# Swin attention on eight cores: projections ahead of selectors and output projection, raw copy first on ScalarE

## The edit

In a step of TensorE the projection of queries and keys, or of values, stands ahead of the selector matmuls and of the output projection; before, it stood behind both. In a step of ScalarE the copy of the raw values product stands first; before, it stood behind probT, exp and, at the end of a pass, the squares of the next layer norm. The waits go with their instructions, and no instruction is added or dropped. Queries and selectors meet in steps 8, 12, 16 and 20 of a pass, values and output projection in steps 10, 14, 18, 22 and 26.

```diff
                             last.then_inc(sa["av"], 1)
+                        for s, project in ((queries_in(i), queries_of), (values_in(i), values_of)):
+                            if s is not None:
+                                if i >= 2:
+                                    pe.wait_ge(sa["tev"], at("tev", 2 * NI, 2 * (i - 2) + 1))
+                                elif i == 0:
+                                    pe.wait_ge(sa["qkev"], at("qkev", 2 * NW, 3))
+                                project(s)
                         s = behind(i, 2 * PAIR)
                         if s is not None:
                             pe.wait_ge(sa["rcp"], at("rcp", NW, s))
...
                             pe.wait_ge(sa["nrm"], at("nrm", NW, s))
                             pe.matmul(pair_bank(s)[:, 0:STRIP], tw[:, it, TW["p"]:TW["p"] + P], osb[:, :],
                                       start=True, stop=True).then_inc(sa["pj"], 1)
-                        for s, project in ((queries_in(i), queries_of), (values_in(i), values_of)):
-                            if s is not None:
-                                if i >= 2:
-                                    pe.wait_ge(sa["tev"], at("tev", 2 * NI, 2 * (i - 2) + 1))
-                                elif i == 0:
-                                    pe.wait_ge(sa["qkev"], at("qkev", 2 * NW, 3))
-                                project(s)
...
                     for i in range(SLOTS):
+                        s = behind(i, 2 * PAIR - 1)
+                        if s is not None:
+                            act.wait_ge(sa["av"], at("av", NI, PAIR * s + PAIR - 1))
+                            if s:
+                                act.wait_ge(sa["nrm"], at("nrm", NW, s - 1))
+                            act.activation(oraw[:, :], pair_bank(s)[:, 0:STRIP], ACT.Copy).then_inc(sa["oev"], 1)
                         g = i - 2
...
                             act.activation(strip_square(k), stream(k), ACT.Square).then_inc(s_sqa, 1)
-                        s = behind(i, 2 * PAIR - 1)
-                        if s is not None:
-                            act.wait_ge(sa["av"], at("av", NI, PAIR * s + PAIR - 1))
-                            if s:
-                                act.wait_ge(sa["nrm"], at("nrm", NW, s - 1))
-                            act.activation(oraw[:, :], pair_bank(s)[:, 0:STRIP], ACT.Copy).then_inc(sa["oev"], 1)
                         if queries_in(i) is not None:
```

## The computation

```python
qkv = (xw @ p['qkv_w'].T + p['qkv_b']).reshape(B_, N, 3, NH, HD).transpose(2, 0, 3, 1, 4)
q, k, v = (qkv[0], qkv[1], qkv[2])
attn = jnp.einsum('bhnd,bhmd->bhnm', q * SCALE, k)
attn = attn + p['rpb'][rpi].transpose(2, 0, 1)[None]
if shift > 0:
    ...
attn = jax.nn.softmax(attn, axis=-1)
o = jnp.einsum('bhnm,bhmd->bhnd', attn, v).transpose(0, 2, 1, 3).reshape(B_, N, C)
o = o @ p['proj_w'].T + p['proj_b']
```

## Baseline

| what | before |
|---|---|
| median of 3 runs | 879.76 us (878.76 to 879.9) |
| the profiled execution's own time | 878.13 us |
| its span on the slowest core (core 5) | 876.2 us |
| PE busy | 775.5 us (89%) |
| ACT busy | 564.1 us (64%) |
| DVE busy | 483.0 us (55%) |
| POOL busy | 281.3 us (32%) |
| mean granted TensorE clock, core 5 | 0.960 |
| square on ScalarE (L867) just ahead of the last strip's raw copy, first pass | 0.52 us, from 175.85 us on |
| reciprocal of the last strip (L929), first pass | from 176.79 us on |

### Its profile

How to read it: one execution, slowest core, us unless ns; L and a number is a source line. 1 busy time by engine, 2 the same in 40 slices (tenths; PEclk the granted TensorE clock), 3 DMA queues, 4 the chain that set the end, 5 groups by cost and what they waited for, 6 DMA issues and landing times.

```text
span 876.2 us, 22006 instructions; the slowest of 8 cores (869.5 to 876.2 us)
## 1 busy us (share of the span) xinstructions
PE 775.5 (89%) x8959; PEld 453.6 (52%) x8959; DVE 483.0 (55%) x819; ACT 564.1 (64%) x1092; POOL 281.3 (32%) x273
## 2 busy tenths in 40 slices
PE   5978888979788898997999899989989996999994
PEld 2536666633466665354844574476358433543442
DVE  5566566634665665357573674559165756353342
ACT  1466666667566665766777667776767776355662
POOL 4054444401444454021510060033006100254663
PEclk9979999979699999899999999999999999799998
DMA  4150000000000000001000000000000000546862
GB/s 93 10 192 18 17 18 16 3 0 1 15 18 17 18 13 2 1 1 50 2 1 1 1 2 0 1 2 1 1 1 1 1 1 1 106 108 122 156 140 50
DMA packets 31914, 26.29 MB, mean 30 GB/s; under 512 B 19829, under 2 KB 30453, under 8 KB 31654
## 3 DMA queue, kind: packets, MB, share of 16 engines
q1 hardware_dynamic: 31422, 24.78, 12.6%
q10 hardware_dynamic: 392, 0.09, 0.0%
HBM read 20.08 MB, written 1.81 MB: 25 GB/s over the span
## 4 chain that ended last, share of the span: by engine, by line
PE 73%; ACT 12%; DVE 7%; issue 5%; POOL 1%; DMA 1%; POOLq 0%; ACTq 0%; DVEq 0%; SPq 0%
PE psum L234 9%; PE psum L395 8%; PE psum L386 7%; PE psum L764 6%; PE psum L1656 5%; PE psum L1665 4%; PE psum L1230 3%; ACT prob L860 3%; PE psum L1241 3%; PE psum L1144 2%; ACT probT L853 2%; PE psum L746 2%; PE psum L1219 2%; PE psum L789 2%; PE psum L1361 2%
## 5 line engine op out<-in xcount | busy, mean ns | idle before, releaser
L943 POOL TENSOR_TENSOR ssb<-ssb,smax 128x784 f32<-128x784 f32 x64 | 96.1, 1502 | 122.5 <-DVE smax L918 122.5
L234 PE MATMUL psum<-KS,spread 128*128 128x396 f32 (+1 forms) x240 | 99.4, 539 | 8.0 <-ACT KS L247 2.8
L253 ACT ACTIVATE rs<-psum,rows 128x396 f32<-128x396 f32 (+1 forms) x128 | 74.5, 590 | 49.4 <-PE psum L234 45.4
L1723 ACT ACTIVATE hid<-psum,mv 128x396 f32<-128x396 f32 x128 | 65.3, 592 | 34.5 <-PE psum L1656 34.5
L853 ACT ACTIVATE probT<-psum 128x392 f32<-128x392 f32 x128 | 57.1, 495 | 45.5 <-PE psum L764 45.5
L764 PE MATMUL psum<-ident,prob 113*128 113x113 f32 x512 | 65.8, 274 | 21.9 <-issue 18.0
L1321 POOL TENSOR_TENSOR qs<-raw,qm 99x512 f32<-99x512 f32 x16 | 17.2, 1077 | 205.2 <-DVE qm L1291 205.2
L386 PE MATMUL psum<-XN,w1p 64*128 64x396 f32 (+1 forms) x384 | 75.8, 520 | 5.8 <-ACT hid L415 3.5
L1744 DVE SCALAR_TENSOR_TENSOR pos<-psum,mv,KS 128x396 f32<-128x396 f32 x64 | 40.0, 630 | 71.8 <-PE psum L1665 62.3
L415 ACT ACTIVATE hid<-psum,lv 128x396 f32<-128x396 f32 x128 | 63.4, 611 | 21.7 <-PE psum L386 21.7
L764 PEld LDWEIGHTS psum<-ident,prob 113*128 113x128 f32 x512 | 52.7, 147 | 43.7 <-issue 29.0
(11 more groups left out here) (215 smaller groups left out, 1535.1 us busy)
## 6 DMA issues: line engine op xcount, KB each, us to landing
KS<-moe_weights SPq DMA_DIRECT2D x128, 99.0 KB, 3.6
Y<-qk SPq DMA_DIRECT2D x224, 12.2 KB
lw<-in_lin_w SPq DMA_DIRECT2D x4, 512.0 KB, 8.6
pos<-in_positions SPq DMA_DIRECT2D x1, 1584.0 KB, 9.6
out<-raw SPq DMA_DIRECT2D x14, 99.0 KB
tw<-in_tok_w SPq DMA_DIRECT2D x2, 512.0 KB, 5.3
rel<-in_rpb_rev SPq DMA_DIRECT2D x49, 3.1 KB, 2.5
mw<-in_moe_w SPq DMA_DIRECT2D x1, 520.0 KB
```

The source lines that it names most:

```text
L234: pe.matmul(banks[var_banks[k % NV]][:, 0:width], spread[:, :], square_of(k), start=True, stop=True).then_inc(s_var, 1)
L253: act.activation(rs[:, (it * CH + k) % RS, 0:width], banks[var_banks[k % NV]][:, 0:width], ACT.Abs_reciprocal_sqrt, bias=eps).then_inc(s_r ...
L943: pool.tensor_tensor(ssb[:, i % 3, :, :], ssb[:, i % 3, :, :], smax[:, i % 3, :].unsqueeze(2).broadcast_to([P, U, WIN]), ALU.subtract).the ...
L1723: act.activation(hid[:, i % 8, :], banks[UP[i % 4]][:, 0:CW], ACT.Gelu, bias=mv[:, MV["f1"] + e:MV["f1"] + e + 1]).then_inc(sm["gelu"], 1)
```

## Expected

The TensorE-ScalarE chain, with 0.69 and 0.84 us holes per strip, was taken to bound the Swin passes. Gains of 2.8, 2.8 and 0.3 us make 5.9 a pass, 11.8 for two, taken as 11.5: 868.3 us, range 864.8 to 872.8.

## On the chip

The edit saved 1.5% of the run time.

The changed kernel takes 867.56 us (median of four runs), against 879.26 us for the kernel before (median of four). The ratio of the two is 0.9854, 95% interval 0.9823 to 0.9884, so it is 1.2 to 1.8% faster. The profiled run is the fastest of them, 864.11 us. Its slowest core has a mean granted clock of 0.958, that of the kernel before 0.960, so the clock has no part in the gain.

A forecast was written before the change was run, and what follows sets the result against it.

The forecast's parts named there:

- Queries ahead of the selectors: Swin passes, TensorE: queries are stored about 1.06 us earlier, closing the 0.69 us hole in 4 steps, 2.8 us a pass.
- The selectors' result can wait: TensorE steps with queries and selectors: the selectors' result is not needed for two steps, so issuing them later costs nothing.
- Values ahead of the output projection: TensorE: closes the 0.84 us hole; probT begins 0.3 us later, 0.56 us kept in 5 steps, 2.8 us a pass.
- The copy frees VectorE's reciprocal: VectorE: reciprocal freed about 2 us earlier by the moved raw copy; slack for the scores' chain, no time by itself.
- At the end of a pass the copy no longer stands behind a square: ScalarE, end of each pass: the raw copy no longer waits behind a 0.52 us square, gaining about 0.3 us.
- The maximum subtraction on GpSimd: GpSimd before exp: ends only some 0.2 us before exp would want it, so 11.5 us was taken instead of 11.8.
- The sum: Both Swin passes: 5.9 us gained a pass, 11.8 us for two, taken as 11.5 us.
- The way to a slower kernel: ScalarE: copy waits for value products or delays probT 0.49 us in 16 strips, holes move; about 888 us; slower 0.02.

## Afterwards

### Why the prediction was right

The main cause: TensorE waited, at the transposes, for ScalarE to store the queries (0.69 us) or the values (0.84 us) from the two PSUM banks that the transposes use as well. Issuing these projections before the selectors or the output projection makes the storing run beside that other matmul work, and both holes close. With TensorE's order changed and the raw copy left in its old place the kernel took 866.04 us (ratio 0.9852 to before, interval 0.9834 to 0.9871), the same as the whole change (0.9854). With the copy moved alone it took 878.49 us (0.9994, interval 0.9981 to 1.0008).

- **Queries ahead of the selectors close a 0.69 us hole in 4 steps of a pass, 2.8 us.** Right. The undisturbed steps went from 4.92 to 4.19 us, 0.73 each. The transposes' own first part fell from 0.59 to 0.55 us as well, which makes up the 0.04. With the queries moved alone the kernel took 872.45 us, 6.75 less, and the hole behind the values kept its 0.84 us.
- **The selectors' result can wait.** Right. They start one projection (0.86 us) later, and no step stretched for it.
- **Values ahead of the output projection close the 0.84 us hole, but the raw copy hands back 0.3 us of it, so that 0.56 is kept in 5 steps.** The mechanism was right, the copy's price was set too high: it delays probT by 0.12 us, and 0.3 was assumed. The step went from 5.07 to 4.21 us (0.86 less), and the step behind it from 2.40 to 2.52, so 0.74 us is kept. I had added whole recorded lengths on ScalarE, 0.59 us for the eviction and 0.49 for the copy. The starts in the timeline are only 0.49 and 0.37 us apart (117.87, 118.36, 118.73): neighbouring records overlap by 0.10 and 0.12 us. So probT began 0.82 us after the transposes' start (median over the cores) instead of 0.70. The Trainium skill, "Perfetto Trace Analysis", section "DVE / Act Engine Instruction (TENSOR_ADD, Activation, etc)", says that the record of a VectorE or ScalarE instruction runs until the write is acknowledged, while the next instruction may begin to fetch its data once the first has finished executing. The trace agrees, by those overlaps.
- **The copy frees VectorE's reciprocal about 2 us earlier, which is slack and no time.** The conclusion was right, the size was wrong. The copy itself starts 1.8 us earlier against the step's transposes (0.44 us behind their start instead of 2.23). The reciprocal starts only 0.7 us earlier (2.05 for 2.76), because VectorE is then still busy with the maximum. The slack is worth nothing: with the copy in its old place the step behind the values' step took 2.40 us, against 2.52 with the copy first.
- **At the end of a pass the copy no longer stands behind a square, 0.3 us.** Right, slightly small: 0.40 us in pass 1 and 0.43 in pass 2.
- **The maximum subtraction on GpSimd ends only about 0.2 us before exp would want it, so 11.5 instead of 11.8 us.** The margin was about right. In the steps that had 0.87 to 1.02 us of it before (median of the cores), 0.13 to 0.28 us are left in the changed kernel. No cost came of it: exp starts 0.38 us after the second half of probT starts, in the regular steps of both kernels, and it shows no idle time for GpSimd on the page after. The 0.3 us taken off had no cause.
- **The sum.** Undisturbed steps give 4 x 0.73 + 5 x 0.74 + 0.4 = 7.0 us a pass, 14.0 for two, against my 11.8. The passes and their ends gave 13.1 in the traces. The missing 0.9 us is almost all in pass 1: step 24, in which nothing was moved, grew from 3.56 to 3.92 us, the steps with values at 14, 18, 22 and 26 gained 0.68 to 0.83 us instead of 0.86, and the queries' step 20 gained 0.58 instead of 0.73. I had not counted these losses; the traces show pauses of TensorE there. That 868.3 us was forecast for 867.56 measured is partly luck: errors of opposite sign, the copy's price (1.8 us of gain too little over ten steps) and these pauses (0.9 us too much), nearly met. By the ratio, 0.9854, the new time is 866.4 us and the gain 12.8 us, against 11.5 forecast.
- **The way to a slower kernel, the copy delaying probT by its whole 0.49 us or waiting for the products, in all 16 strips.** It did not come. The products of the step before ended 2.8 us before the copy starts (median of the cores). The delay is 0.12 us, and only in the ten steps where ScalarE comes straight from storing the values and evicting the output projection.

The page before shows TensorE 89% busy, and 12 us came out of it with the busy time unchanged or higher (775.5 to 779.7 us). The Trainium skill, "Perfetto Trace Analysis", section "Identifying the Most-Contended Engine", warns that matmul occupancy is no measure of how near the engine is to its limit, and its "Optimization Strategy" goes by the gaps and what ends them. This case bears that out: the 0.69 and 0.84 us gaps named the gain, the share of busy time did not.

### What to carry to other kernels

When an in-order engine issues two independent groups in one step, issue first the one whose result another engine must evict before the first engine's next work; the other group then covers the eviction. Here that swap was worth 0.73 and 0.86 us a step. Before a reorder on a second engine rides along with it, ask whether that engine is idle at the old place: the raw copy of this kernel stood in a wait that cost nothing, and in front it held the chain up by 0.12 us in ten steps and gave back 0.4 us at two pass ends. When many short instructions are added up on ScalarE, use the distance of their starts, not their recorded lengths.

### What the runs showed of the hardware that was not expected

- **TensorE pauses within a group of products, and goes on a nearly fixed time after a transfer of instructions has ended.** Step 24 of pass 1 takes 3.92 us in the changed kernel on the mean of the cores, 4.27 with the values alone moved, 3.56 before, and 3.33 with the queries alone or the copy alone moved. The kernel before and the one with the copy alone moved have the same order on TensorE, so 0.2 us of this is scatter. The pauses (0.94 us at 134.99 in the kernel with TensorE's part alone, 0.76 at 125.84 with the values alone) stand between instructions of one line that wait for no other engine. The traces of the six kernels have 76 places, on all their cores together, where two neighbouring records of the products (L789, L796) or of the value projection (L713) start 0.4 us or more apart within the Swin passes: 5 before, 8 each with the queries or the copy alone, 11 with TensorE's part, 19 in the changed kernel and 25 with the values alone. In all 76 the next record starts 1.20 to 1.60 us after the end of a transfer of instructions on DMA queue 8, while from that transfer's start it is 2.20 to 3.01 us. The page after lists that queue, 72 transfers of 16 KB:

```profile
q8 instruction: 72, 1.18, 0.6%
```

- **The value projections run slower in three of their new places, by the same pauses.** From the first to the last record of a group took 0.92 us in nearly all strips of the kernel before. In the changed kernel the groups at steps 14, 18 and 22 of pass 1 take 1.02, 1.01 and 1.12 us on the mean of the cores, and those of pass 2 still 0.92. In one core's chain that reads as 1.33 us instead of 1.07. In the three kernels that move the values these groups have 24 gaps of 0.13 to 0.77 us between two starts, and they too end 1.25 to 1.61 us after a transfer on queue 8.

By this timing TensorE waits for its instructions at these places. No run changed the transfers or the number of instructions, so this is argued from the traces alone; that more such pauses come because the other holes are closed is likely and not shown. It concerns about 1 us of the 13.
